# Four matmuls on a cleared tile ahead of the first product of an eight-core chain kernel

**Profiler page.** One profiled execution on the slowest core, in us unless ns is written; L12 is line 12 of the kernel. 1 busy time (PEld: TensorE's weight loads), 2 busy tenths in 40 slices (PEclk: granted clock), 3 DMA queues, 4 the chain that ended last, 5 costly groups with the idle time before them and its releaser, 6 DMA issues.

```text
span 496.1 us, 7823 instructions; the slowest of 8 cores (491.9 to 496.1 us)
## 1 busy us (share of the span) xinstructions
PE 461.6 (93%) x3093; PEld 237.1 (48%) x3093; DVE 328.4 (66%) x569; ACT 232.8 (47%) x409; POOL 247.5 (50%) x127
## 2 busy tenths in 40 slices
PE   3998888999999999999999999999999999996993
PEld 1464554744445434635545655445455345772330
DVE  0377745988788866767777857878312699834584
ACT  1311211354445665565554655667875513664141
POOL 6000033077929969759769579689599100000000
PEclk9989797999999999999999999999999999999798
DMA  5900055540000004600325000000000000100102
GB/s 128 272 3 2 3 133 134 135 111 0 0 3 1 2 0 110 147 1 1 76 53 128 1 1 1 3 1 2 0 1 0 2 0 1 43 1 0 42 1 85
DMA packets 10260, 20.20 MB, mean 41 GB/s; under 512 B 2480, under 2 KB 3504, under 8 KB 10224
## 3 DMA queue, kind: packets, MB, share of 16 engines
q1 hardware_dynamic: 9120, 17.65, 13.9%
q0 software_dynamic: 528, 1.18, 1.0%
q10 hardware_dynamic: 576, 0.87, 0.9%
HBM read 4.95 MB, written 2.10 MB: 14 GB/s over the span
## 4 chain that ended last, share of the span: by engine, by line
PE 73%; DVE 10%; issue 10%; SPq 2%; DMA 2%; ACT 2%; POOLq 0%; POOL 0%; ACTq 0%; DVEq 0%
PE ps L1247 24%; PE ps L1276 15%; PE ps L1325 14%; PE ps L1300 11%; DVE mxh L853 2%; SPq L524 2%; PE ps L1561 2%; DMA stream<-in_x 1%; PE ps L1518 1%; PE ps L1335 1%; PE ps L1338 1%; DVE k L983 1%; ACT xn L1159 1%; DVE st L731 1%; DVE qe L975 1%
## 5 line engine op out<-in xcount | busy, mean ns | idle before, releaser
L640 POOL TENSOR_TENSOR acc<-acc,prob 128x1024 f32<-128x1024 f32 x81 | 190.1, 2381 | 4.5 <-ACT prob L1106 2.8
L853 DVE TENSOR_REDUCE mxh<-ps 128x1 f32<-128x512 f32 x256 | 161.0, 682 | 41.6 <-PE ps L1300 41.2
L1106 ACT ACTIVATE prob<-ps 128x512 f32<-128x512 f32 x256 | 140.2, 595 | 91.3 <-PE ps L1276 89.2
L1276 PE MATMUL ps<-qs,ks 97*128 97x512 f32 x256 | 117.6, 470 | 0.0
L1300 PE MATMUL ps<-ks,qs 96*128 96x512 f32 x256 | 102.7, 417 | 0.9
L1276 PEld LDWEIGHTS ps<-qs,ks 97*128 97x128 f32 x256 | 47.6, 188 | 70.9 <-ACT prob L1106 52.0
L1325 PE MATMUL ps<-prob,vo 128*32 128x512 f32 x512 | 75.0, 604 | 0.8 <-ACT prob L1106 0.8
L633 POOL TENSOR_TENSOR acc<-prob 128x1024 f32<-128x1024 f32 x16 | 37.8, 2375 | 68.9 <-ACT prob L1106 47.6
L649 POOL TENSOR_TENSOR rstd<-gve,minus_half 128x2 f32<-128x2 f32 x6 | 4.2, 699 | 116.4 <-DVE gve L761 116.4
L1300 PEld LDWEIGHTS ps<-ks,qs 96*128 96x128 f32 x256 | 48.9, 193 | 19.6 <-DVE mxh L853 10.2
L1247 PE MATMUL ps<-xn,wqk 128*128 128x512 f32 x64 | 34.5, 676 | 3.4 <-DVE lo L842 2.6
(11 more groups left out here) (150 smaller groups left out, 504.2 us busy)
## 6 DMA issues: line engine op xcount, KB each, us to landing
ks<-hi SPq DMA_DIRECT2D x28, 128.0 KB, 2.3
qs<-hi SPq DMA_DIRECT2D x24, 128.0 KB, 2.3
stream<-in_x SPq DMA_DIRECT2D x4, 512.0 KB, 7.8
out<-xn SPq DMA_DIRECT2D x4, 512.0 KB, 2.7
ks<-lo SPq DMA_DIRECT2D x14, 128.0 KB, 2.3
qs<-lo SPq DMA_DIRECT2D x12, 128.0 KB, 2.3
wqk<-in_wqk SPq DMA_DIRECT2D x1, 512.0 KB, 7.3
wkv<-in_wkv SPq DMA_DIRECT2D x1, 512.0 KB, 8.2
```

Source lines behind the costliest of these rows:

```text
L640: pool.tensor_tensor(acc[:, total, :], acc[:, total, :], prob[:, now, heads, :], ALU.add)\
L853: dve.tensor_reduce(mxh[:, k, e:e + 1], ps[:, max_bank(b, at), :], AX_X, ALU.max, negate=True).then_inc(max_ok.sem, 1)
L1106: act.activation(prob[:, at % PROBS, h, :], ps[:, k % 2, :], ACT.Exp).then_inc(p_ok.sem, 1)
L1276: pe.matmul(ps[:, k % 2, :], ks[0:STACK + 1, (u // 2) * Q4 + head, s * P:(s + 1) * P], qs[0:STACK + 1, u, head, :], start=True, stop=True) ...
```

**Old kernel.**

| what | value |
|---|---|
| time, median of 3 runs | 498.04 us (497.51 to 559.92) |
| the profiled execution | 497.93 us |
| its span, slowest core | 496.1 us (cores: 491.9 to 496.1) |
| mean granted TensorE clock of that core | 0.968 |
| TensorE busy with matmuls | 461.6 us (93%) |
| VectorE, ScalarE, GpSimd busy | 328.4, 232.8, 247.5 us |
| share of TensorE in the chain that ended last | 73% |

**Reference program.**

```python
def _L0_conv_ref(x, Wq, bq, Wk, bk, Wv, bv, Wr, br, gamma, beta, running_mean, running_var):
    Q = _conv1x1(x, Wq, bq).reshape(b * cr, m, n)
    K = _conv1x1(x, Wk, bk).reshape(b * cr, m, n)
    V = _conv1x1(x, Wv, bv).reshape(b * cr, m, n)
    corr = jnp.einsum('gik,gjk->gij', Q, K)
    attn = jax.nn.softmax(corr, axis=-1)
    y = jnp.einsum('gij,gjn->gin', attn, V).reshape(b, cr, m, n)
    y = _conv1x1(y, Wr, br)
    ...
    return y + x

def reference(x, ...):
    x = _L0_conv_ref(x, ...)   # 1x1 products, row attention
    x = _L1_conv_ref(x, ...)   # group norm, 8 heads, softmax over 1024 tokens, projection
    x = _L2_conv_ref(x, ...)   # group norm, linear attention, group norm, gelu, product
    x = _L3_conv_ref(x, ...)   # filter up by 2, leaky ReLU, filter down by 2
    return x
```

**Modification.** VectorE's first instruction now clears `total`, and TensorE, ahead of its wait for the weights, waits for that and multiplies the cleared tile with itself four times into bank 7. The result is overwritten later. Besides, the lists of events are written out more finely: a product of several matmuls becomes two events (`l0qa`, `l0qax`), a step of the attention becomes two turns, and every key k of PERIOD becomes 2k + 1. The two events of a product stand next to each other everywhere, and the other engines join them again (`whole`).

```diff
+ZEROS = 4
+SECOND_PIECES = frozenset(f"{name}x" for name in (
+    "l0qa", "l0qb", "l0ka", "l0kb", "l0va", "l0vb", "q0a", "q0b", ...
+))
 FIRST = (
-    "l0qa.0", "flipq.0", "l0qb.0", "l0ka.0", "l0kb.0", ...
+    "l0qa.0", "l0qax.0", "flipq.0", "l0qb.0", "l0qbx.0", "l0ka.0", "l0kax.0", "l0kb.0", "l0kbx.0", ...
 PERIOD = (
-        3: ("join0.0",), 5: ("rowmax0.0",), 9: ("wr0b.1",), 14: ("join1.0", "rowmax1.0"), ...
+        7: ("join0.0",), 11: ("rowmax0.0",), 19: ("wr0b.1",), 29: ("join1.0", "rowmax1.0"), ...
         def walk(side, lead, step):
...
-                        step(b, n, pair)
-                        for event in PERIOD[b].get(2 * n + pair, ()):
-                            side(event)
+                        for turn in range(2):
+                            step(b, n, pair, turn)
+                            for event in PERIOD[b].get(4 * n + 2 * pair + turn, ()):
+                                side(event)
+        def whole(side):
+
+            def one(event):
+                name, image = event.split(".")
+                if name in SECOND_PIECES:
+                    side(f"{name[:-1]}.{image}")
+                elif f"{name}x" not in SECOND_PIECES:
+                    side(event)
+            return one
...
         @block.vector
         def _(dve):
+
+            dve.memset(total[:, :], 0.0).then_inc(zero_ok.sem, 1)
...
         @block.tensor
         def _(pe):
+
+            pe.wait_ge(zero_ok.sem, 1)
+            for _ in range(ZEROS):
+                pe.matmul(ps[:, 7, :], total[:, 0:P], total[:, :], start=True, stop=True)
             pe.wait_ge(wq_in.sem, 16)
...
-            def half(hf, weights, src, bank):
-
-                return product(ps[:, bank, :],
-                               [(w, s[:, hf * HALF:(hf + 1) * HALF]) for w, s in zip(weights, src)])
+            def half(hf, piece, weights, src, bank):
+
+                at = slice(hf * HALF, (hf + 1) * HALF)
+                return pe.matmul(ps[:, bank, :], weights[piece], src[piece][:, at], start=(piece == 0),
+                                 stop=(piece == CT - 1))
...
-            def qkv0(j, m, hf, bank):
-                if m == 0:
+            def qkv0(j, m, hf, piece, bank):
+                if m == 0 and piece == 0:
                     pe.wait_ge(x_in[j][hf].sem, x_in[j][hf](0, 1))
-                half(hf, [wq0[:, kt, m * CR:(m + 1) * CR] for kt in range(CT)], channel_tiles(stream[j]), bank)\
-                    .then_inc(l0_mm.sem, 1)
+                ins = half(hf, piece, [wq0[:, kt, m * CR:(m + 1) * CR] for kt in range(CT)],
+                           channel_tiles(stream[j]), bank)
+                if piece:
+                    ins.then_inc(l0_mm.sem, 1)
...
-            def step(b, n, pair):
-                between = [(*half_step, e) for half_step in maxima_at(b, n, pair) for e in range(2)]
-                for turn in range(2):
-                    logits(b, n, 2 * pair + turn)
-                    for product_of in between[turn * len(between) // 2:(turn + 1) * len(between) // 2]:
-                        max_product(*product_of)
-                if pair == 0 and (b or n):
+            def step(b, n, pair, turn):
+                logits(b, n, 2 * pair + turn)
+                for product_of in products_at(b, n, pair, turn):
+                    max_product(*product_of)
+                if (pair, turn) == (0, 1) and (b or n):
```

More of the change, by code:

```diff
@@ L89 @@
 AHEAD = {
-    0: ("av1z.1",), 1: ("y0b.1",), 2: ("q1a.0", "q1b.0"), 5: ("k1a.0", "v0a.0"), 7: ("joinf.0", "v0b.0"),
-    8: ("rowmaxf.0", "y0t.1", "k1b.0"), 9: ("v1a.0", "wr0a.1"),
+    0: ("av1z.1",), 1: ("y0b.1",), 2: ("q1a.0", "q1ax.0", "q1b.0", "q1bx.0",), 5: ("k1a.0", "k1ax.0", "v0a.0", "v0ax.0",), 7: ("joinf.0", "v0b.0", "v0bx.0",),
+    8: ("rowmaxf.0", "y0t.1", "k1b.0", "k1bx.0",), 9: ("v1a.0", "v1ax.0", "wr0a.1"),
 }
@@ L342, in chain_kernel @@
         early_in = signal("early_in", 0)
+        zero_ok = signal("zero_ok", 0)
         consts_in = signal("consts_in", 0)
@@ L488, in maxima_at, with products_at @@
             return [(h // (2 * STEPS), h // 2 % STEPS, h % 2) for h in range(*done)]
+        def products_at(b, n, pair, turn):
+            between = [(*half_step, e) for half_step in maxima_at(b, n, pair) for e in range(2)]
+            return between[turn * len(between) // 2:(turn + 1) * len(between) // 2]
         def walk(side, lead, step):
@@ L600, in _ @@
                 sp.dma_start(dst[tuple(slice(None) for _ in dst.shape)], src).then_inc(consts_in.sem, 16)
-            walk(side, nothing, nothing)
+            walk(whole(side), nothing, nothing)
             sp.wait_ge(stored.sem, stored(IMAGES, 0))
@@ L617, in _, with add @@
             pool.tensor_tensor(inv0[:, :], inv0[:, :], minus_half[:, :], ALU.pow).then_inc(prep_p.sem, 1)
-            def add(b, n, pair):
+            def add(b, n, pair, turn):
+                if turn == 0:
+                    return
                 u = n // NT
@@ L676, in stack_late @@
                     first_queries(pool, 1, h, late_stack[h])
-            walk(side, nothing, add)
+            walk(whole(side), nothing, add)
         @block.vector
         def _(dve):
+            dve.memset(total[:, :], 0.0).then_inc(zero_ok.sem, 1)
             def prepare():
@@ L844, in low, with maximum, maxima @@
                     .then_inc(lo1_ok.sem, 1)
-            def maxima(b, m, pair):
+            def maximum(b, m, pair, e):
                 head, tile = maxima_of(b, m, pair)
                 k = 4 * head + tile
+                at = Q4 * m + 2 * pair + e
+                dve.wait_ge(max_mm.sem, max_mm(b, at + 1))
+                dve.tensor_reduce(mxh[:, k, e:e + 1], ps[:, max_bank(b, at), :], AX_X, ALU.max,
+                                  negate=True).then_inc(max_ok.sem, 1)
+            def maxima(b, m, pair):
                 for e in range(2):
[L851 to L854, removed]
+                    maximum(b, m, pair, e)
             def maxima_joined(b, t):
@@ L1074, in side @@
                     result3(i, digit, bank)
-            def step(b, n, pair):
-                for half_step in maxima_at(b, n, pair):
-                    maxima(*half_step)
-            walk(side, maxima, step)
+            def step(b, n, pair, turn):
+                for product_of in products_at(b, n, pair, turn):
+                    maximum(*product_of)
+            walk(whole(side), maxima, step)
         @block.scalar
@@ L1090, in _, with exponential @@
             act.wait_ge(early_in.sem, 16 * len(early))
-            def exponentials(b, n, pair):
+            def exponential(b, n, pair, turn):
                 at = b * STEPS + n
[L1094 to L1106, removed]
+                h = 2 * pair + turn
+                if h == 0 and at >= PROBS:
+                    old, was = divmod(at - PROBS, STEPS)
+                    act.wait_ge(av_mm.sem, av_mm(old, was + 1))
+                    u, s = was // NT, was % NT
+                    if s == NT - 1:
+                        act.wait_ge(sum_mm.sem, sum_mm(old, u + 1))
+                    else:
+                        act.wait_ge(add_ok.sem, adds_through(old, was))
+                k = Q4 * n + h
+                act.wait_ge(s_mm.sem, s_mm(b, k + 1))
+                act.activation(prob[:, at % PROBS, h, :], ps[:, k % 2, :], ACT.Exp).then_inc(p_ok.sem, 1)
             def unit_out(b, u):
@@ L1237, in stack_keys @@
                 stack_part(act, 0, 1, 0, stack_ok[0])
-            walk(side, nothing, exponentials)
+            walk(whole(side), nothing, exponential)
         @block.tensor
         def _(pe):
+            pe.wait_ge(zero_ok.sem, 1)
+            for _ in range(ZEROS):
+                pe.matmul(ps[:, 7, :], total[:, 0:P], total[:, :], start=True, stop=True)
             pe.wait_ge(wq_in.sem, 16)
@@ L1452, in wr, with qk1 @@
                     pe.wait_ge(yc0_ok.sem, yc0_ok(j, 1))
-                half(hf, [wr0[:, ct * P:(ct + 1) * P]], [yc0[j][:, :, :].rearrange("p h w -> p (h w)")], bank)\
+                at = slice(hf * HALF, (hf + 1) * HALF)
+                pe.matmul(ps[:, bank, :], wr0[:, ct * P:(ct + 1) * P],
+                          yc0[j][:, :, :].rearrange("p h w -> p (h w)")[:, at], start=True, stop=True)\
                     .then_inc(wr_mm.sem, 1)
-            def qk1(b, g, part, hf, bank):
+            def qk1(b, g, part, hf, piece, bank):
@@ L1457, in qk1 @@
                 k = 2 * g + part
-                if k == 0 and hf == 0:
+                if k == 0 and hf == 0 and piece == 0:
                     pe.wait_ge(xn1_ok.sem, xn1_ok(b, 2))
-                half(hf, [wqk1[:, kt, k * P:(k + 1) * P] for kt in range(CT)], channel_tiles(xn1), bank)\
-                    .then_inc(qk1_mm.sem, 1)
-            def v1(b, g, m, bank):
-                for t in range(4 * m, 4 * m + 4):
+                ins = half(hf, piece, [wqk1[:, kt, k * P:(k + 1) * P] for kt in range(CT)], channel_tiles(xn1), bank)
@@ L1465, in v1 @@
```

(105 more changed lines are left out.)

**Estimate beforehand.** The chain was taken to run through TensorE's wait for the image and 24 matmuls begun at half clock. Of at most 3.1 us, a gain of about 0.8 us was likeliest: 498.0 - 0.8 = 497.2 us, range 495.0 to 499.0 us.

**Outcome.** The kernel needs nearly the same time, 0.29% less.

The changed kernel takes 497.06 us (median of 22 runs) against 497.98 us for the kernel before (22 runs beside it). The ratio is 0.9971, 95% interval 0.9958 to 0.9983: 0.3% faster, about 1.4 us (0.0029 x 498), between 0.8 and 2.1 us. The two medians are of all runs; this ratio and all further ones are made without the runs in which cores had a lower granted clock and took longer, and the medians without them are 496.61 and 497.97 us. The forecast was 497.2 us.

What follows compares the result with a forecast made beforehand.

Steps and rivals of the forecast that it cites:

- the limit of the gain: Slow start of the 24 matmuls on the first image costs 3.1 us, the most the change can give, 0.6%.
- the lists: The finer lists of events leave every engine's order as it was, so they add nothing to the time.
- how long the added work lasts: Ahead of the image: clearing and four matmuls at 0.86 us, 3.4 us together, end near 5 us.
- that what is gained at the first products is passed on: From the 24 first matmuls to ScalarE and row attention, whatever they lose or gain, at most 3.1 us, is passed on.
- later falls of the clock shift the end: In later stretches, clock falls (mean 0.87 from 28 to 40 us) can shift the end a microsecond either way.

**Why the prediction was right in its time, and where it was wrong.**

The prediction was 497.2 us, within 495.0 to 499.0 us, and the time was 497.06 us. The gain was forecast at 0.8 us and measured at 1.4 us (0.8 to 2.1). That the time came out so near is luck: two errors worked against each other.

**Right: the limit of the gain.** The prediction read that the first matmuls on the image start at half speed (weight loads 0.86 us apart, later 0.43 us) and that 24 of them at full speed would take 10.3 us. They took 10.54 us in every core after the change, against 12.17 to 13.42 us before. That is the main cause of the outcome: TensorE's clock is already high when the image lands (it rose at 4.6 to 7.7 us, before the change at 11.2 to 14.1 us), worth 2.15 us in the mean of the cores. The 3.1 us of the prediction is the figure of the core with the slowest start; the other seven had less to gain. With the clearing and the finer lists kept but the four products taken out, the kernel took 497.09 us beside 497.27 us of the kernel before (ratio 1.0009, 0.9992 to 1.0026), and the matmuls were slow again. The Trainium skill states the same of the start, in "TensorE: Matmul & The Clock Gate", section "What's actually happening": throttled is the default, and activity lifts it. The spacing of 0.86 us at the start and 0.43 us later agrees.

**Right: the lists.** The prediction said that the finer lists of events leave every engine's order as it was and add nothing. The run without the products shows no gain by them.

**Wrong: how long the added work lasts.** The prediction counted four matmuls of 0.86 us, 3.4 us, ending near 5 us, with over 3 us idle behind them. It took the time of one matmul instruction for that of one product. The trace before has 24 matmul instructions for six products of two calls, so one call in the code is two instructions. The four calls were eight instructions; they started at 1.45 us and lasted 5.2 to 6.8 us, with 0.2 to 2.5 us of idle time to the image. Hence the clock was high in all eight cores, not in some as the prediction had it. A kernel with two calls is what the prediction had in mind: 3.4 to 3.8 us of work and 2.4 to 4.0 us idle. Its clock did rise ahead of the image in four of the eight cores, as the prediction expected of such work, but it fell again between 0.8 us ahead of the first matmul on the image and 1.2 us behind it; not one core had 10.54 us, and the kernel took 496.94 us, ratio 1.0000 (0.9986 to 1.0014).

**Wrong: that what is gained at the first products is passed on.** The prediction took the chain as straight from the products to the row attention, so that a full gain of 3.1 us would show as 3.1 us. Of the 1.64 us by which the products ended earlier in the mean of the cores (2.15 us less an image that landed 0.5 us later in that execution), 0.31 us was left once the row attention was half done. In its middle TensorE stops at a fixed place of its instructions until 2.2 to 2.8 us behind the start of a 16 KB packet on the instruction queue. That packet shares the DMA engines with the weights being loaded. Before the change it started at 23.9 us, just as these loads ended (23.9 us; idle 0.93 us in the mean). After it TensorE came to this place 1.6 us sooner, among the loads, and the packet started only 0.25 us sooner (idle 2.35 us). With 1 MB of the weights held back the idle time was 0.79 us and the changed kernel took 494.66 us, 0.9952 (0.9935 to 0.9970) of the kernel before; the same holding in the kernel before gave 497.08 us, ratio 1.0000. So with the loads held back in both kernels the four products are worth 2.4 us, against 1.4 us without holding. The intervals of these times overlap; that the waiting instructions take the lead is shown by the stages: with held loads 2.03 us of 2.10 us were left when the row attention resumed. With 1 MB more of weights the idle time was 4.21 us, against 1.67 us in the changed kernel on the same chip. This step was not in the prediction at all, though the trace before shows the idle line of 0.5 to 1.6 us in each core.

The Trainium skill, "Runtime: NRT & Kernel Launch", section "Instruction fetch mechanics", says that instructions come in blocks of 16 KiB over a DMA queue of the sequencer's own, and that the cost of crossing a block is mostly hidden. The packet of 0.02 MB on the instruction queue agrees; that it is mostly hidden does not hold in this stage, where TensorE stood for 0.2 to 5.1 us.

**Right in kind: later falls of the clock shift the end.** The prediction allowed a microsecond either way. In the row attention the granted clock fell to 0.5 for a mean of 6.8 us after the change and 5.1 us before, which takes back up to 0.85 us more (1.7 us at half speed). The run with held loads shows such a loss by itself: a lead of 2.03 us as the work resumes is 1.55 us when the eight-head attention begins. That the longer time at the low clock is what took it was not tried.

**Open.** In the traced executions without holding only 0.13 us of the lead was left when the eight-head attention began, less than the 1.4 us that the times show; the rest is not traced. The eight cores' mean span fell by only 0.34 us between the two profiled executions while the slowest core's fell by 1.5 us. One execution each can't divide the measured 1.4 us between an earlier mean and a smaller spread of the cores; the first products' spread did go, from 1.25 us to nothing. With held loads in both, over the runs that the ratios are made of, the mean span of the cores fell by 2.1 us (493.3 to 491.2) and that of the slowest core by 2.8 us (495.3 to 492.5), so there most of the gain is in the mean. It also stays open whether the work on TensorE makes the image land later: its matmuls started at a mean of 8.76, 8.37, 8.50 and 8.54 us in the four executions with four products and at 8.25, 8.30 and 8.34 us in those without.

**What to carry to other kernels.**

Where TensorE waits idle for its first data and its first matmuls run at half the later pace, work on a cleared tile ahead of them can return the difference, but count it in instructions of the trace (an f32 product here is two) and let it reach to the arrival of the data. Work of 5.2 to 6.8 us that ended 0.2 to 2.5 us ahead of the data gave the clock in all eight cores; 3.4 to 3.8 us of it that ended 2.4 to 4.0 us ahead gave no core the full gain, in four because the clock had not risen and in four because it fell again. Then look for the next thing that is bound to the time and not to the work: an idle line "issue" in a run of small matmuls with the instruction queue's packet just ahead of its end means that instructions wait, and large loads in flight make that longer. Loads that are not needed for long are then worth issuing after that point: here the change with them held was 0.5% ahead of the kernel before (0.30% to 0.65%), and 0.3% without (0.17% to 0.42%), while holding them in the kernel before gave nothing.

**What was not expected of the hardware.**

A single 16 KB packet of instructions comes late when weights are in flight: with 1 MB less of them the idle time in TensorE was 0.79 us, with them 2.35 us in one execution and 1.67 us in another, and with 1 MB more 4.21 us. Multiplying a cleared tile by itself raised the clock as real data does: all eight cores ran the matmuls behind it in 10.54 us. A clock that had risen was not kept until it was needed: after 3.4 to 3.8 us of such work it rose at 4.3 to 5.7 us in four cores and was at 0.5 again at 7.7 to 9.1 us.
